# Output additions one fixup earlier, three strip buffers for v's weights, and next-batch statistics from a ring of x loads

### Which function is being tuned?

```python
def _L0_ffn_ref(x, Wq, bq, Wk, bk, Wv, bv, Wr, br, Wo, bo):
    dist = softmax(mean(x @ Wr + br, axis=1))          # over the whole sequence
    top_vals, top_idx = top_k(dist, 4)
    ...                                                # g: gates of the 4 heads
    Qk, Kk, Vk = (take(x @ W + b, top_idx) * g for W, b in ...)   # 64 columns a head
    attn = softmax(Qk @ Kk.T / sqrt(64))               # 2048 x 2048, not causal
    return concat(attn @ Vk) @ Wo + bo

x = x + 0.5 * _L0_ffn_ref(layernorm(x), ...)
x = x + _L0_attn_ref(layernorm(x), ...)     # ends in a layernorm of each head's 128 values
x = x + 0.5 * _L0_ffn_ref(layernorm(x), ...)
```

### What was edited?

The output addition of a tile moves from behind the fixup three units after its own to in front of it (`OUT_SLOT` from u + 3 to u + 2, with a call place of its own). The strips of v's weights get three buffers, loaded and reloaded by SyncE's queue; three strips are centred before the first projections are evicted, the rest in the loop. The next batch's statistics and means read all 16 tiles from a ring of four buffers filled by SyncE's queue, each tile read a second time for its normalisation except the last four; GpSimd's early loads are gone. The normalised tiles follow at fixed places of the pass.

```diff
-        self.wv_strip = zf[:, 1024:2048]
-        self.x_early = [ra[:, c0:c0 + D] for c0 in (3072, 5120, 6144, 7168)]
+        self.x_early = [self.wselg.bitcast(F32)[:, i * D:(i + 1) * D] for i in range(4)]
+        self.wv_strips = [ra[:, c0:c0 + D] for c0 in (5120, 6144, 7168)]
...
-OUT_SLOT = [u + 3 for u in TILE_UNIT]
+OUT_SLOT = [u + 2 for u in TILE_UNIT]
...
-NEXT_STATS = list(range(11, 22)) + [23, 25, 27, 29, 31]
+NEXT_STATS = {n: (2 * p, 2 * p + 2) for p, n in enumerate((4, 30, 40, 50, 60, 70, 80, 90))}
+NEXT_MEANS = {n + 8: two for n, two in NEXT_STATS.items()}
+NEXT_AT = {0: 50, 1: 54, 2: 58, 3: 62, 4: 70, 5: 78, 6: 86, 12: 90, 13: 92, 7: 94, 14: 100, 15: 102, 8: 104, 9: 110, 10: 118,
+           11: 126}
...
# dve_ffn_attn
+    if centring:
+        for ch in range(3):
+            centre_values(ch)
     evict((0, 1))
...
     for n in range(0, FFN_GROUPS, 2):
         if n % 4 == 0 and n:
-            slot(n // 4 - 1)
+            fixup(n // 4 - 1)
         if n in PROJ_LATER:
             evict(PROJ_LATER[n])
-        if centring and n < 2 * NC:
-            centre_values(n // 2)
-    for u in range(UNITS - 1, OUT_SLOT[-1] + 1):
-        slot(u)
+        if centring and n < 2 * (NC - 3):
+            centre_values(3 + n // 2)
+        if n % 4 == 2 and n >= 6:
+            outputs((n - 6) // 4)
+        if next_batch:
+            next_tasks(n)
+    fixup(UNITS - 1)
...
# pool_ffn
-        if f == 0 and tt % 2 == 0:
-            ch = tt // 2
-            if ch:
-                g.wait_ge(k.wv, ch)
-            g.dma_start(out=k.wv_strip, in_=w["attn_wvT"][ch * 128:(ch + 1) * 128, :]).then_inc(k.d_wv, 16)
...
# SyncE
+def load_strip(q, k, ch):
+    q.dma_start(out=k.wv_strips[ch % 3], in_=k.wts["attn_wvT"][ch * 128:(ch + 1) * 128, :]).then_inc(k.d_wv[ch % 3], 16)
...
         for ch in range(NC):
             store_centred(q, k, ch)
+            if ch + 3 < NC:
+                load_strip(q, k, ch + 3)
...
+def load_next(q, k, b, tt):
+    if tt < 2:
+        q.wait_ge(k.wpair, 4 * (2 * b + 2))
+    elif tt == 2:
+        q.wait_ge(k.fq, PROJS * (2 * b + 1) + PROJ_AT["v", 1, 3] + 1)
+    elif tt == 3:
+        q.wait_ge(k.xa, 16 * (2 * b + 2))
+    else:
+        q.wait_ge(k.s_acc, 16 * (2 * b + 1) + tt - 3)
+    xv = k.x_io.rearrange("(b t p) f -> b t p f", b=NB, p=128)
+    q.dma_start(out=k.x_early[tt % 4], in_=xv[b + 1, tt]).then_inc(k.d_early[tt % 4], 16)
```

More of the change, by code:

```diff
@@ L199, in __init__ @@
         self.d_x = [a(f"d_x{i}") for i in range(NT)]
-        self.d_early = [a(f"d_early{i}") for i in range(NT - EARLY_FROM)]
+        self.d_early = [a(f"d_early{i}") for i in range(4)]
         self.d_y = [a(f"d_y{i}") for i in range(NT)]
@@ L209, in __init__ @@
         self.d_aw = [a(f"d_aw{i}") for i in range(3)]
-        self.d_wv = a("d_wv")
+        self.d_wv = [a(f"d_wv{i}") for i in range(3)]
         self.d_wc = [a(f"d_wc{i}") for i in range(2)]
@@ L266, in ln_input @@
         tt = ln_tile(L, i)
-        return self.x_early[tt - EARLY_FROM] if L == 3 and tt >= EARLY_FROM else self.x_tile(tt)
+        return self.x_early[tt % 4] if L == 3 and tt >= EARLY_FROM else self.x_tile(tt)
     def x_tile(self, tt):
@@ L364 @@
 EARLY_FROM = 12
-NEXT_ORDER = list(range(EARLY_FROM, NT)) + list(range(EARLY_FROM))
 ONES = [(i, i + 1) for i in range(NT)]
 TWOS = [(i, i + 2) for i in range(0, NT, 2)]
-LN_GROUPS = [g for b in range(NB) for g in (TWOS[:7] + ONES[14:] if b else ONES, TWOS, TWOS[:7] + ONES[14:])]
-NEXT_STATS = list(range(11, 22)) + [23, 25, 27, 29, 31]
[L378 to L388, removed]
+LN_GROUPS = [ONES, TWOS, TWOS[:7] + ONES[14:], TWOS, TWOS, TWOS[:7] + ONES[14:]]
+FIRST_NORMS = {}
+for _lo, _hi in TWOS[:7]:
+    for _i in range(_lo, _hi):
+        FIRST_NORMS.setdefault(OUT_SLOT[_hi - 1] + 3 + _i - _lo, []).append(_i)
+NEXT_STATS = {n: (2 * p, 2 * p + 2) for p, n in enumerate((4, 30, 40, 50, 60, 70, 80, 90))}
+NEXT_MEANS = {n + 8: two for n, two in NEXT_STATS.items()}
+NEXT_AT = {0: 50, 1: 54, 2: 58, 3: 62, 4: 70, 5: 78, 6: 86, 12: 90, 13: 92, 7: 94, 14: 100, 15: 102, 8: 104, 9: 110, 10: 118,
+           11: 126}
+NEXT_ORDER = list(NEXT_AT)
+NEXT_NORMS = {NEXT_AT[tt]: [j] for j, tt in enumerate(NEXT_ORDER)}
 def rstd_count(L, tt):
@@ L422, in ln_tile, with ln_stat @@
         return QT_ORDER[i]
+    return NEXT_ORDER[i] if L == 3 else i
+def ln_stat(L, i):
     return NEXT_ORDER[i] if L == 3 else i
@@ L841, in act_ffn_attn @@
     groups = LN_GROUPS[L] if L < 3 * NB else []
-    stats_slot = NEXT_STATS if ci else OUT_SLOT
-    log_at = {4 * stats_slot[hi - 1] + 10: (lo, hi) for lo, hi in groups if ci or hi < NT}
+    if ci:
+        log_at = {n + 5: group for n, group in NEXT_STATS.items()} if groups else {}
+    else:
+        log_at = {4 * OUT_SLOT[hi - 1] + 14: (lo, hi) for lo, hi in groups if hi < NT}
     for n in range(FFN_GROUPS):
@@ L850, in act_ffn_attn @@
             act_rstd_log(s, k, c, L, log_at[n])
-        if n - 2 in log_at:
-            act_rstd_exp(s, k, c, L, log_at[n - 2])
+        if n - 1 in log_at:
+            act_rstd_exp(s, k, c, L, log_at[n - 1])
     for n in sorted(log_at):
@@ L855, in act_ffn_attn @@
             act_rstd_log(s, k, c, L, log_at[n])
-        if n + 2 >= FFN_GROUPS:
+        if n + 1 >= FFN_GROUPS:
             act_rstd_exp(s, k, c, L, log_at[n])
@@ L975, in dve_ln_stats @@
     bn = k.ln_bn[tt % 2]
-    x = k.ln_input(L, tt)
+    x = k.x_early[tt % 4] if L == 3 else k.ln_input(L, tt)
     if n >= 2:
@@ L985, in dve_ln_apply @@
     n = 16 * L + tt
-    one = slice(tt, tt + 1)
+    one = slice(ln_stat(L, tt), ln_stat(L, tt) + 1)
     if L == 0 and tt >= 8:
@@ L991, in dve_ln_apply @@
     v.tensor_scalar(ln_slot(k, L, tt), k.ln_input(L, tt), k.ln_mu[:, one], k.ln_r[:, one],
-                    ALU.subtract, ALU.mult)._wait_ge(k.s_rstd, rstd_count(L, tt)).then_inc(*c.on(k.s_out))
+                    ALU.subtract, ALU.mult)._wait_ge(k.s_rstd, rstd_count(L, ln_stat(L, tt))).then_inc(*c.on(k.s_out))
 def dve_mean(v, k, c, R, tt):
-    x, r, acc = k.ln_input(3 * (R // 2) + 2 * (R % 2), tt), k.ln_r[:, tt:tt + 1], k.acc[R % 2]
+    x = k.x_early[tt % 4] if R == 2 else k.ln_input(3 * (R // 2) + 2 * (R % 2), tt)
+    r, acc = k.ln_r[:, tt:tt + 1], k.acc[R % 2]
     if tt == 0:
@@ L1101, in first_norm, with stats_next_batch, mean_next_batch, norm_next_batch @@
         dve_ln_apply(v, k, c, 3 * b + 1, i)
-    def stats_next_batch(j):
+    def stats_next_batch(tt):
+        v.wait_ge(k.d_early[tt % 4], 16 * (tt // 4 + 1))
+        dve_ln_stats(v, k, c, 3 * b + 3, tt)
+    def mean_next_batch(tt):
+        v.wait_ge(k.s_rstd, rstd_count(3 * b + 3, tt))
+        dve_mean(v, k, c, 2 * b + 2, tt)
+    def norm_next_batch(j):
         tt = NEXT_ORDER[j]
-        if tt >= EARLY_FROM:
-            v.wait_ge(k.d_early[tt - EARLY_FROM], 16)
-        else:
+        if tt < EARLY_FROM:
             v.wait_ge(k.d_x[tt], 16 * (b + 2))
-        dve_ln_stats(v, k, c, 3 * b + 3, j)
-    def norm_next_batch(j):
         dve_ln_apply(v, k, c, 3 * b + 3, j)
-        dve_mean(v, k, c, 2 * b + 2, j)
     def centre_values(ch):
-        strip = k.wv_strip.rearrange("p (h d) -> p h d", h=NH)
-        v.reduce_sum(k.wv_mean, strip, axis=AX.X)._wait_ge(k.d_wv, 16 * (ch + 1)).then_inc(*c.on(k.dve))
+        strip = k.wv_strips[ch % 3].rearrange("p (h d) -> p h d", h=NH)
+        if ch:
+            v.wait_ge(k.wv, ch)
+        v.reduce_sum(k.wv_mean, strip, axis=AX.X)._wait_ge(k.d_wv[ch % 3], 16 * (ch // 3 + 1)).then_inc(*c.on(k.dve))
         v.tensor_scalar(k.wv_mean, k.wv_mean, -1.0 / 128, None, ALU.mult)._wait_ge(*c.at).then_inc(*c.on(k.dve))
@@ L1126, in centre_values, with outputs @@
                         k.wv_mean[:, :, None].broadcast_to([128, NH, 128]), ALU.add)._wait_ge(*c.at).then_inc(*c.on(k.wv))
-    def slot(u):
-        if u < UNITS:
-            fixup(u)
+    def outputs(u):
         if u in OUT_SLOT:
@@ L1138, in slot, with next_tasks @@
                 first_norm(i)
[L1139 to L1143, removed]
+    def next_tasks(n):
+        for tt in range(*NEXT_MEANS.get(n, (0, 0))):
+            mean_next_batch(tt)
+        for tt in range(*NEXT_STATS.get(n, (0, 0))):
+            stats_next_batch(tt)
+        for j in NEXT_NORMS.get(n, []):
+            norm_next_batch(j)
     v.memset(k.vstrips.rearrange("p (a c) -> p a c", c=65)[:, :, 64:65], 1.0).then_inc(*c.on(k.vinit))
@@ L1157, in dve_ffn_attn @@
         if n % 4 == 0 and n:
-            slot(n // 4 - 1)
+            fixup(n // 4 - 1)
         if n in PROJ_LATER:
             evict(PROJ_LATER[n])
-        if centring and n < 2 * NC:
-            centre_values(n // 2)
-    for u in range(UNITS - 1, OUT_SLOT[-1] + 1):
-        slot(u)
+        if centring and n < 2 * (NC - 3):
[5 more added lines that the diff above has]
+    fixup(UNITS - 1)
+    for u in range(UNITS - 1, OUT_SLOT[-1] + (5 if ci == 0 else 1)):
+        outputs(u)
+    if next_batch:
+        for n in sorted(NEXT_NORMS):
+            if n >= FFN_GROUPS:
```

(56 more changed lines are left out.)

### Where does the old version spend its time?

The page is one execution under the profiler, slowest core; times in us unless marked ns, Lnnn a source line. Parts: engine busy times, 40 slices in busy tenths (PEclk is TensorE's granted clock), DMA queues, the critical chain, the costliest instruction groups (busy, mean ns, idle before and its releaser), DMA issues.

```text
span 1915.2 us, 52869 instructions; the slowest of 8 cores (1883.9 to 1915.2 us)
## 1 busy us (share of the span) xinstructions
PE 1600.8 (84%) x21588; PEld 1087.8 (57%) x21588; DVE 1152.1 (60%) x2645; ACT 1215.7 (63%) x1464; POOL 449.8 (23%) x512
## 2 busy tenths in 40 slices
PE   5777779998899998697667877999889999959775
PEld 1354554445678886374444655444467888836554
DVE  5454458886577888433763354788746878853222
ACT  1135884556989996156662677455588899813785
POOL 2361100002332322361117311000132332227000
PEclk9787899998999999799787998999999999969997
DMA  9621843236422223303884064332652222240122
GB/s 224 105 95 35 140 75 74 83 78 166 70 38 45 46 47 53 49 5 88 185 190 89 8 114 90 70 83 70 160 95 35 47 46 43 44 67 2 54 74 75
DMA packets 266159, 151.10 MB, mean 79 GB/s; under 512 B 230516, under 2 KB 236676, under 8 KB 265928
## 3 DMA queue, kind: packets, MB, share of 16 engines
q1 hardware_dynamic: 231654, 73.71, 20.7%
q0 software_dynamic: 33216, 73.74, 16.7%
q10 hardware_dynamic: 1058, 0.27, 0.1%
HBM read 78.66 MB, written 35.72 MB: 60 GB/s over the span
## 4 chain that ended last, share of the span: by engine, by line
PE 62%; ACT 13%; DVE 11%; DMA 8%; issue 6%; POOL 1%; another core or an unknown queue 0%; DVEq 0%; POOLq 0%
PE ps L654 17%; PE ps L743 12%; PE ps L720 7%; PE ps L593 5%; PE ps L699 5%; PE ps L614 4%; PE ps L529 3%; DVE x_res L1091 3%; ACT scr L847 3%; PE ps L544 3%; ACT scr L918 3%; DMA y<-x_res 3%; ACT reg_a L847 2%; PE ps L532 2%; DMA big_b<-qk_strm 2%
## 5 line engine op out<-in xcount | busy, mean ns | idle before, releaser
L918 ACT ACTIVATE scr<-ps 128x1024 bf16<-128x1024 f32 x364 | 353.5, 1032 | 44.6 <-PE ps L720 43.9
L593 PE MATMUL ps<-qk_strm 64*128 64x128 bf16 x4096 | 199.0, 232 | 122.1 <-DVE x_res L1091 70.1
L593 PEld LDWEIGHTS ps<-qk_strm 64*128 64x128 bf16 x4096 | 133.3, 100 | 190.5 <-issue 179.7
L743 PE MATMUL ps<-big_b,scr 128*128 128x129 bf16 x2912 | 227.2, 224 | 16.9 <-issue 6.4
L654 PE MATMUL ps<-big_b,reg_a 128*128 128x512 bf16 x1024 | 226.6, 379 | 3.2 <-DVE zstrip L1085 3.2
L847 ACT ACTIVATE scr<-ps 128x1024 bf16<-128x1024 f32 x172 | 168.7, 1032 | 90.9 <-PE ps L593 90.8
L847 ACT ACTIVATE reg_a<-ps 128x1024 bf16<-128x1024 f32 x172 | 167.7, 1032 | 83.9 <-PE ps L593 83.3
L743 PEld LDWEIGHTS ps<-big_b,scr 128*128 128x128 bf16 x2912 | 177.2, 99 | 43.0 <-issue 24.1
L918 ACT ACTIVATE qk_strm<-ps 128x1024 bf16<-128x1024 f32 x180 | 179.9, 1033 | 18.6 <-PE ps L720 18.2
L1453 POOL TENSOR_TENSOR scr<-scr,tri_bf 128x256 bf16<-128x256 bf16 x174 | 117.2, 677 | 282.4 <-ACT scr L918 282.4
L1082 DVE RECIPROCAL stats<-ps 128x2 f32<-128x2 f32 x128 | 21.5, 168 | 255.4 <-PE ps L614 253.7
(11 more groups left out here) (170 smaller groups left out, 2814.1 us busy)
## 6 DMA issues: line engine op xcount, KB each, us to landing
x_res<-x POOLq DMA_DIRECT2D x32, 512.0 KB, 8.1
y<-x_res POOLq DMA_DIRECT2D x32, 512.0 KB, 4.5
vhat_d<-vprod SPq DMA_DIRECT2D x32, 258.0 KB, 2.8
qhat_d<-zstrip SPq DMA_DIRECT2D x32, 256.0 KB, 2.0
big_b<-vhat_d POOLq DMA_DIRECT2D x4, 1032.0 KB, 8.6
zstrip<-attn_wvT POOLq DMA_DIRECT2D x8, 512.0 KB
big_b<-attn_wqT POOLq DMA_DIRECT2D x16, 256.0 KB, 3.9
big_b<-attn_wkT POOLq DMA_DIRECT2D x16, 256.0 KB, 5.2
```

Of the source, the lines that this page charges most:

```text
L593: i = t.matmul(pw[:, hi * 512 + j * 128:hi * 512 + (j + 1) * 128], k.ksel[hi * 64:(hi + 1) * 64, hp * S + kt * 128:hp * S + (kt + 1) * 128 ...
L743: i = t.matmul(k.pb[m % 2][:, hi * 129:(hi + 1) * 129], k.p_core[n % 6][:, c0:c0 + 128], k.values(kt)[:, p * 129:(p + 1) * 129], start=(kt ...
L918: s.activation(out=k.p_core[n % 6], in_=core_buffer(k, "scores", n), func=AF.Exp, scale=0.125)._wait_ge(k.cs, CORE_GROUPS * b + n + 1).the ...
```

### What were the times without the change?

| what | value |
|---|---|
| time, median of 3 | 1914.84 us (1903.17 to 1972.98) |
| the profiled execution | 1916.79 us, span 1915.2 us on the slowest core |
| busy PE / ACT / DVE / POOL | 1600.8 / 1215.7 / 1152.1 / 449.8 us |
| chain that ended last | PE 62%, ACT 13%, DVE 11%, DMA 8%, issue 6% |
| line 1091 (`add_output`) in that chain | 3% |
| y<-x_res stores in that chain | 3% |
| x_res<-x loads | 32 of 512.0 KB, median 8.1 us from issue to landing |
| mean TensorE clock granted, slowest core | 0.924 of full speed |

### Faster or slower?

The kernel now needs 3.3% less time.

The changed kernel takes 1847.13 us (median of 4 runs) beside 1912.2 us for the kernel before; the ratio is 0.9669 with a 95% interval of 0.9567 to 0.9772, so it is faster by about 63 us. The profiled execution itself took 1843.2 us, its span 1841.7 us. In some executions one die (four of the eight cores) ran at a lower granted clock than the other; the ratios leave these out, the medians in us do not, and the one kernel that was profiled so (the bias additions held back) is read from cores 4 to 7, on the other die.

The account below looks back on a forecast made before the run. The bound was taken to be a ring of three PSUM score tiles passed between PE, ACT and DVE in the four feed-forward passes; 18 + 36 + 10 = 64 us off 1914.84 gave 1850 us, range 1805 to 1895.

Parts of the forecast that it names:

- The additions: Output additions in the four feed-forward passes: one fixup earlier, they run while PE still attends; about half of 70.1 us, 36 us.
- the strips: Centring of v's weights, first pass: three strips loaded ahead take loads off the chain; 18 us counted.
- the ring of x loads: Next batch's statistics: separate loads free waits for y stores and reloads; 10 us counted after additional traffic and DVE work.
- ACT's own pace takes part of it back: Output additions: ACT's pace limits the gain, so about half is counted, 36 us over four passes.
- loads taken off the chain: First pass, v's weights: three strips loaded ahead remove the loads from the chain, up to 26 us.
- work moved ahead: First pass: VectorE still does eight centrings, three now before the first evictions; 8 us allowed.
- the statistics wait for stores of y and for reloads into the same tiles: Next batch's statistics: GpSimd's queue waits 80.0 us in 12 stores, ACT 13.2 us for statistics; 10 us counted.
- The other side that the prediction named: SyncE's queue: x loads ahead of transposes hold back output matmuls; 130 us lost, about 1980 us; slower by over 2%: 0.06.

### Why was the prediction right, and what its parts were worth?

The time was forecast at 1850 us and came at 1847.13 us; the sum was 64 us and the ratio gives about 63. That it came so close was luck: two of its three terms were mis-sized and one was wrong, and the errors cancelled. The additions gave 59 us where 36 were counted, the strips 11 us in the trace where 18 were, and the ring of x loads cost pass 1 6.6 us where it was to give 10; together about 63 us.

The main cause of the measured outcome is the output addition in front of the next fixup. Alone in the old kernel it gave a ratio of 0.9692 (0.9615 to 0.9769), about 59 us; the changed kernel with only this put back had 0.9952 (0.9901 to 1.0004). In the old order VectorE waited for a later unit's last matmul before it read the output tile, and the tile is one of three that scores and outputs share. PE's score matmuls waited 70.1 us for these additions; with the addition moved they wait 3.9 us.

The prediction counted half of the 70.1 us, 36 us, because "ACT's own pace takes part of it back". That step was too timid. ACT had room: in pass 3 of the old kernel it idled 30.7 of 117 us, 22 us of it in listed waits for PE (16.6 and 5.6 us), and with the additions moved 11.5 of 98 us. In the changed kernel the chain there is ACT's exponentials alone for 60 us. ACT's pace is reached only once the wait is gone, as pass 3, in which nothing but the additions moved, shows by falling from 116.2 to 97.4 us. A part of the 59 us can lie in PE's clock, but a small one in this pass: PE's busy time fell by 3.9 us (86.0 us at a granted clock of 0.91 of full speed, 82.1 us at 0.99) where the pass lost 18.8. Of the 59 us, 46.6 lie between the first and the last additions of the four passes; the other 12 lie between the passes and are not explained.

The centring of v's weights was counted at 18 us, 26 us for loads taken off the chain less 8 us for work moved ahead. The loads did leave the chain, where seven of them had stood for 27.4 us, but the first output addition came only 11 us sooner than in the kernel with the additions alone (151.2 against 162.4 us). The 26 us were about right; what took them back was mis-sized, 15 us and not 8, mostly because the sum had no term for GpSimd. In the old order GpSimd's bias additions stopped for each strip, and its next additions ran while VectorE waited for a load. With the strips from another queue GpSimd runs its 16 additions back to back, 38.9 us, while VectorE works on three of the strips: two subtractions then take 3.33 us instead of 1.23, and with three scalings and three other small operations VectorE needs 13.5 us more. With these additions held back until the strips were done, all these instructions were short again and the first addition came 12 us sooner. The Trainium skill, page SBUF — State Buffer, section "Who interferes with whom", says that a VectorE instruction with two inputs in SBUF and a GpSimd instruction that reads SBUF exclude each other for their whole length, and that a VectorE instruction in a mode that uses both ports contends with GpSimd too; the trace agrees for two inputs, with 3.33 against 1.23 us and 2.38 against 0.22 us, and for the reduction with its one input, which kept its 1.21 us. The small scaling has one input and took 1.2 to 1.9 against 0.17 us; whether it ran in such a mode no trace shows.

The ring of x loads was counted at 10 us and gave nothing that shows: with the two other parts alone the kernel had 0.9650 (0.9577 to 0.9723), against the full change's 0.9669 (0.9567 to 0.9772), and pass 1 took 118.8 to 126.5 us on the eight cores without the ring and 129.1 to 135.2 us with it. The prediction's step was that the statistics wait for stores of y and for reloads into the same tiles, and that separate loads free them. Half of it held: with the additions alone, seven stores stood on the chain of pass 1 for 46 to 52 us on every core, and with the ring none does. What failed is that the pass would get shorter by it. Another path took over, in which, among others, VectorE's statistics stand for 14 to 19 us, where they had 3 to 5 us with the additions alone, and ACT's wait for them is 19.3 us, where it was 14.3 us without the ring (medians of the cores). Nor did that wait come from the reloads: on one core of the old kernel VectorE waited for no reload in pass 1, and ACT still waited 10.1 us for the statistics.

The wait goes with the order of the work: ACT asks for the variances five exponentials after the place at which VectorE may start them, VectorE has an output addition, and further on also means and normalised tiles, in its order, and ACT stops with its exponentials waiting behind. The Trainium skill, page PSUM — Partial Sum Buffer, section "Engine vs sequencer instructions", calls ScalarE's and VectorE's queues strict FIFO; the waits agree, each with ACT idle up to 4.5 us. With the request three exponentials later, and the means and SyncE's x loads two groups later, the wait was 8.8 us and pass 1 took 125.0 us; which of these moves did it was not separated. The wait isn't the whole cost of the ring either: with the additions put back, pass 1 took 137.9 us where the old kernel had 128.8, and ACT's wait was 11.7 against 10.6 us (medians of the cores). What else the ring costs stays open.

The other side that the prediction named, output matmuls held back by transposes behind the x loads, did not come about on that scale: on the slowest core they waited 6.2 us once for a transpose in pass 1, and three transposes stood on the chain there for 13.3 us, where 130 us were feared.

### What carries over to other kernels?

Where engines share a short ring of buffers, read who waits for the reader of each entry, and let the reader go ahead of work that nobody waits for soon: here one place in VectorE's order was worth 59 us, with no instruction added or removed. When a wait is removed by giving an engine its own loads, look at what the freed engines now do at the same time: GpSimd, no longer paced by the strips, took back 12 of the 23 us that could be had (11 seen, 12 more once its additions were held back). And a wait that is taken off the chain is worth only its lead over the next path: stores of y stood on the chain of pass 1 for 46 to 52 us, left it, and the pass got no shorter but 6.6 us longer on another path, in which VectorE's statistics now stood.

### What did the hardware show that was not expected?

Beside GpSimd's additions of 2.4 us each, two of VectorE's subtractions with both inputs in SBUF took 2.7 times as long (3.33 against 1.23 us), a product of 128x64 numbers 2.38 against 0.22 us, and a scaling of 128x8 numbers eleven times as long (up to 1.93 against 0.17 us); a reduction with one input kept its 1.21 us beside the same additions. The trace shows this as longer busy time of VectorE, not as a wait, so no list of waits names it: it is found by comparing one instruction's duration between two stretches.
